# A recurrent layer with 16 gated experts on eight cores: the statistics move to other iterations, and each engine's order within an iteration is new

## The edit

`STATS_ITER` sets the iteration in which a chunk's statistics are taken. Before, the statistics of chunks 24 and later fell into the iterations with k mod 4 = 0 (marking) and 1 (choosing and gates). After, from chunk 28 on, they fall two iterations earlier, into k mod 4 = 2 and 3; chunks 24 to 27 are taken in iterations 8 and 9. The guesses and Newton steps that follow the statistics move with them. The order of the instructions within an iteration of the loop is new on GpSimd, ScalarE, VectorE and TensorE. No instruction is added, removed or resized.

The hunks are, in order: the table, GpSimd, ScalarE (two), VectorE, TensorE (two).

```diff
--- before.py
+++ after.py
@@ -62,7 +62,8 @@
 OUT_ITER = [n + 2 for n in SILU_ITER]
 
 STATS_ITER = [{12: 2, 13: 2, 14: 3, 15: 3, 16: 5, 17: 5, 18: 6, 19: 6,
-               20: 6, 21: 6, 22: 7, 23: 7}.get(j, j // GROUP * GROUP - 16 + j % GROUP // 2)
+               20: 6, 21: 6, 22: 7, 23: 7,
+               24: 8, 25: 8, 26: 9, 27: 9}.get(j, j // GROUP * GROUP - 18 + j % GROUP // 2)
               for j in range(CHUNKS)]
 
 
@@ -638,41 +639,41 @@
                             newton_step(n, i)
 
             for k in range(SETTLED, LAST_ITER):
+                for g in range(GROUPS):
+                    if SILU_ITER[g] == k:
+                        before_silu(g)
                 for g in group_after(k, MARKED):
                     shift_logits(g)
-                if k == FLIP - 2:
-                    low_values()
                 for n in range(LATE_NORMS, len(NORM_GROUPS)):
                     if newton_iter(n, 0) == k:
                         newton_step(n, 0)
-                for g in range(GROUPS):
-                    if SILU_ITER[g] + 1 == k:
-                        product(g)
                 if chunk(k + SQUARE):
                     first_factor(k + SQUARE)
+                if chunk(k - GATE_LAG):
+                    pairs(k - GATE_LAG)
                 for g in range(GROUPS):
                     if SILU_ITER[g] == k:
-                        before_silu(g)
+                        readout(g)
                 for n in range(LATE_NORMS, len(NORM_GROUPS)):
                     if newton_iter(n, 1) == k:
                         newton_step(n, 1)
                 for n in range(LATE_NORMS, len(NORM_GROUPS)):
                     if newton_iter(n, 2) == k:
                         newton_step(n, 2)
-                if chunk(k - GATE_LAG):
-                    pairs(k - GATE_LAG)
-                if flipped(k + TURN):
-                    low_rows(k + TURN)
                 for g in range(GROUPS):
-                    if SILU_ITER[g] == k:
-                        readout(g)
+                    if SILU_ITER[g] + 1 == k:
+                        product(g)
+                for g in range(GROUPS):
+                    if OUT_ITER[g] == k:
+                        output(g)
+                if k == FLIP - 2:
+                    low_values()
                 for g in group_after(k, CHOSEN):
                     unscaled_gates(g)
                 if chunk(k - GATE_LAG):
                     quarters(k - GATE_LAG)
-                for g in range(GROUPS):
-                    if OUT_ITER[g] == k:
-                        output(g)
+                if flipped(k + TURN):
+                    low_rows(k + TURN)
 
 
             readout(G52)
@@ -969,6 +970,8 @@
                     state_high(FLIP)
 
             for k in range(SETTLED, LAST_ITER):
+                if flipped(k + TURN):
+                    high_rows(k + TURN)
                 for m in {FLIP - 3: (0, 1, 2, 3), FLIP - 2: (4, 5)}.get(k, ()):
                     span_op(m)
                 if chunk(k + NORM):
@@ -977,20 +980,18 @@
                     fourths_out(k + PROD4)
                 if flipped(k):
                     error_wide(k)
-                if flipped(k + TURN):
-                    high_rows(k + TURN)
                 error_out(k)
                 product4_out(k + PROD4)
                 if chunk(k + SQUARE):
                     squares_out(k + SQUARE)
+                if flipped(k):
+                    state_high(k + 1)
+                for g in group_after(k, MARKED):
+                    exponent(g)
                 for g in range(GROUPS):
                     if SILU_ITER[g] == k:
                         tanh(g)
-                if flipped(k):
-                    state_high(k + 1)
                 eighths_out(k + PROD4)
-                for g in group_after(k, MARKED):
-                    exponent(g)
                 if chunk(k + SQUARE):
                     turned_squares_out(k + SQUARE)
                 if k == FLIP - 1:
@@ -1568,50 +1569,60 @@
             for k in range(SETTLED, LAST_ITER):
                 routed, finished = group_after(k, CHOSEN), [g for g in range(GROUPS) if SILU_ITER[g] + 1 == k]
                 fresh = [j for j in range(CHUNKS) if STATS_ITER[j] == k]
-                for j in fresh:
-                    statistics(j)
+                marked_now = [j for g in group_after(k, MARKED) for j in range(*GROUP_SPANS[g])]
                 for g in finished:
                     silu(g)
+                for g in routed:
+                    choose(g)
                 fourth_factor(k)
                 residual(k)
                 if chunk(k + SQUARE):
                     masked_gram(k + SQUARE)
                 if k > REORDERED:
                     second_factor(k + PROD4)
-                for g in routed:
-                    choose(g)
                 for n in range(LATE_NORMS, len(NORM_GROUPS)):
                     if STATS_ITER[NORM_GROUPS[n][1] - 1] + 1 == k:
                         guesses(n)
-                for g in routed:
-                    both_sums(g)
                 if chunk(k - GATE_LAG):
                     gate_experts(k - GATE_LAG)
                 top_logits(k)
+                for j in fresh[0:1]:
+                    statistics(j)
+                for g in group_after(k, MARKED):
+                    mark(g)
+                for j in fresh[1:2]:
+                    statistics(j)
+                for g in routed:
+                    both_sums(g)
+                if chunk(k - GATE_LAG - 1):
+                    sum_experts(k - GATE_LAG - 1)
                 for g in routed:
                     denominator(g)
-                for g in group_after(k, MARKED):
-                    mark(g)
-                for j in fresh:
-                    mean_and_variance(j)
-                if chunk(k - GATE_LAG - 1):
-                    sum_experts(k - GATE_LAG - 1)
-                for g in group_after(k, MARKED):
-                    for j in range(*GROUP_SPANS[g]):
-                        replace(j)
+                if not flipped(k):
+                    update(k)
+                for j in marked_now[0:1]:
+                    replace(j)
                 for g in routed:
                     guarded_divisor(g)
+                for j in fresh[0:1]:
+                    mean_and_variance(j)
+                for j in marked_now[1:2]:
+                    replace(j)
                 third_factor(k + PROD4)
-                if not flipped(k):
-                    update(k)
                 if flipped(k + 1):
                     state_low(k + 1)
                 for g in routed:
                     gate_factor(g)
+                for j in marked_now[2:3]:
+                    replace(j)
+                for j in marked_now[3:4]:
+                    replace(j)
+                for g in routed:
+                    one_over_denominator(g)
                 for g in routed:
                     gates(g)
-                for g in routed:
-                    one_over_denominator(g)
+                for j in fresh[1:2]:
+                    mean_and_variance(j)
                 for g in routed:
                     weights_total(g)
 
@@ -2118,19 +2129,19 @@
                     for n in range(4, 6):
                         memory_piece(k, n)
                 beside(k, 0)
-                if k > REORDERED:
-                    fourth_sum(k + PROD4)
                 if not flipped(k):
                     memory_half(k, 0)
                 if not flipped(k):
                     memory_half(k, 1)
+                if k > REORDERED:
+                    fourth_sum(k + PROD4)
                 beside(k, 1)
                 if k > REORDERED:
                     fourth_power(k + PROD4)
                 beside(k, 2)
                 beside(k, 3)
+                errors(k)
                 beside(k, 4)
-                errors(k)
                 beside(k, 5)
                 beside(k, 6)
                 if chunk(k + SQUARE):
@@ -2142,11 +2153,11 @@
                 gradient_half(k, 1)
                 beside(k, 9)
                 product8(k + PROD4)
-                if chunk(k + GRAM):
-                    gram(k + GRAM)
                 beside(k, 10)
                 if chunk(k + SQUARE):
                     turned_squares(k + SQUARE)
+                if chunk(k + GRAM):
+                    gram(k + GRAM)
                 beside(k, 11)
                 product12(k + PROD4)
                 if k == FLIP - 1:
```

## What the kernel has to compute

```python
xn = _layernorm(x)
v = jnp.einsum('bsd,ed->bse', xn, Wkv[d:, :]) + bkv[d:]

def step(W, inp):                      # scan over the 1024 steps
    xt, vt = inp
    y = xt @ W.T
    err = y - vt
    gW = scale * (err.T @ xt)
    return (W - eta * gW, y)
s = scan(step, W0, (xn, v))

probs = softmax(xn @ router_w.T + router_b)
top_p, top_i = jax.lax.top_k(probs, 6)
top_p = top_p / (sum(top_p) + EPS)
gate = zeros.at[rows, top_i].add(top_p)
out = sum over e of (xn @ expert_w[e]) * gate[:, e:e + 1]
out = out / max(sum(gate), EPS) + EPS * sum(top_p)
return x + s * _silu(out)
```

## The kernel as it stood

| quantity | before |
| --- | --- |
| median of 3 runs | 263.93 us (263.51 to 265.24) |
| the profiled execution's own time | 263.97 us |
| its span on the slowest core | 261.9 us |
| spans of the 8 cores | 260.9 to 261.9 us |
| TensorE matmul busy | 249.8 us (95%) |
| VectorE busy | 226.6 us (87%) |
| GpSimd busy | 191.9 us (73%) |
| ScalarE busy | 166.8 us (64%) |
| TensorE weight loads busy | 233.9 us (89%) |

### Profiler output for the unedited kernel

The page is one execution under the profiler, slowest core; times in us unless marked ns, Lnnn a source line. Parts: engine busy times, 40 slices in busy tenths (PEclk is TensorE's granted clock), DMA queues, the critical chain, the costliest instruction groups (busy, mean ns, idle before and its releaser), DMA issues. The chain is left out here.

```text
span 261.9 us, 9625 instructions; the slowest of 8 cores (260.9 to 261.9 us)
## 1 busy us (share of the span) xinstructions
PE 249.8 (95%) x2833; PEld 233.9 (89%) x2833; DVE 226.6 (87%) x1100; ACT 166.8 (64%) x712; POOL 191.9 (73%) x482
## 2 busy tenths in 40 slices
PE   7799999899999999999999999999999999999993
PEld 7679899798999899989998999989898999999782
DVE  3899877986989899998989899989989797888986
ACT  1369486555766666766677676766666776755493
POOL 4147767687689778987698869987699868674863
PEclk9999999999999999999999999999999999999998
DMA  6999700112121321222112220222212222220000
GB/s 169 286 328 334 268 3 3 23 31 51 23 51 25 64 52 24 51 44 50 37 39 43 51 46 20 55 43 51 44 32 42 53 45 50 44 51 3 13 13 20
DMA packets 32515, 17.50 MB, mean 67 GB/s; under 512 B 29008, under 2 KB 31056, under 8 KB 31568
## 3 DMA queue, kind: packets, MB, share of 16 engines
q1 hardware_dynamic: 32464, 16.89, 26.0%
HBM read 9.02 MB, written 1.05 MB: 38 GB/s over the span
## 5 line engine op out<-in xcount | busy, mean ns | idle before, releaser
L1835 PE MATMUL e_bank<-w_hi,xt 128*128 128x256 f16 x480 | 106.0, 273 | 0.0
L1835 PE MATMUL e_bank<-w_lo,xt 128*128 128x256 f16 x240 | 61.9, 273 | 0.0
L512 POOL TENSOR_TENSOR pair<-prod 128x256 f32<-128x256 f32 x62 | 45.0, 726 | 19.8 <-DVE prod L1222 15.6
L1835 PEld LDWEIGHTS e_bank<-w_hi,xt 128*128 128x128 f16 x480 | 53.0, 113 | 1.0
L709 ACT ACTIVATE xs<-x_all,shift,root 128x256 f32<-128x256 f32 x64 | 37.4, 591 | 8.5 <-DVE shift L1070 7.8
L1222 DVE TENSOR_TENSOR prod<-e_bank,gate 128x512 f32<-128x512 f32 x59 | 40.2, 681 | 1.2 <-POOL gate L540 0.7
L486 POOL TENSOR_TENSOR xs<-xs 128x256 f16<-128x256 f32 x52 | 35.2, 677 | 0.0
L777 ACT ACTIVATE m<-power_bank 128x96 f32<-128x96 f32 x63 | 15.7, 250 | 27.9 <-PE power_bank L1727 27.9
L1835 PEld LDWEIGHTS e_bank<-w_lo,xt 128*128 128x128 f16 x240 | 33.2, 139 | 0.1
L499 POOL TENSOR_SCALAR_AFFINE_SELECT s<-m 128x128 f32<-128x128 f32 x64 | 18.9, 296 | 18.9 <-DVE m L1133 18.8
L1812 PE MATMUL t_bank<-err_wide,xs 128*128 128x32 f32 x204 | 28.6, 236 | 0.0
(11 more groups left out here) (186 smaller groups left out, 786.9 us busy)
## 6 DMA issues: line engine op xcount, KB each, us to landing
x_all<-x_rows SPq DMA_DIRECT2D x7, 1024.0 KB, 19.6
out_rows<-z_sum SPq DMA_DIRECT2D x15, 64.0 KB, 1.9
xt<-xs SPq DMA_TRANSPOSE x52, 2.4
x_all<-x_rows SPq DMA_DIRECT2D x2, 256.0 KB, 3.5
x_all<-x_rows SPq DMA_DIRECT2D x1, 512.0 KB, 6.9
w_raw<-experts SPq DMA_DIRECT2D x1, 512.0 KB, 8.2
bias_state<-small SPq DMA_DIRECT2D x1, 104.5 KB, 5.4
out_rows<-z_sum SPq DMA_DIRECT2D x2, 32.0 KB, 1.5
```

The source lines that it names most:

```text
L512: nc.gpsimd.tensor_tensor(pair[:, j % 3].rearrange("p e c -> p (e c)"), prod[:, j % 3, 0:half].rearrange("p e c -> p (e c)"), prod[:, j % ...
L1835: ins = nc.tensor.matmul(bank[:, own, :], x, w[:, own, :], start=(piece == 0), stop=(piece == PIECES - 1), skip_group_check=True)
```

## Timing with the edit

Run time went down by 3.7%.

The changed kernel takes 254.5 us, the median of 4 runs (254.07 to 254.92), against 264.08 us for the kernel before in the same comparison. The ratio is 0.963, 95% interval 0.959 to 0.967: 9.6 us less. The spans of its 8 cores are 250.6 to 252.9 us. Two of these kernels had together three executions of 280 to 290 us in which the cores of one die showed a lower granted clock; the ratios leave them out.

The account below looks back on a forecast made before the run. TensorE was taken to set the loop's pace, about 3.5 us per iteration, except where it waits for VectorE, 6.1 us in all. Recovering 75% gave 263.9 - 4.6 = 259.3 us, other moves zero, range 256.3 to 264.0 us.

Parts of the forecast that it names:

- TensorE waited 6.1 us: Loop over k: TensorE waits for VectorE 3.9 us for the fourth factor and 2.2 us for the state's low part.
- 75% of it, 4.6 us: Share of TensorE's 6.1 us of waits for VectorE counted as recovered, giving 263.9 - 4.6 = 259.3 us.
- the 4.29 us: Interval between errors matmuls in the one iteration of four with routing and two statistics; excess of 0.79 us over 3.50 us.
- The other changes on GpSimd, ScalarE and TensorE: Reordering on these three engines, of work said to be not waited for much; counted as zero.
- no other wait of TensorE comes near it: Among TensorE's waits, none was said to come near the 6.1 us that VectorE's order costs.
- the pace of 3.50 to 3.52 us: Spacing of errors matmuls in the other iterations of the loop, taken as TensorE's own pace of about 3.5 us.
- its floor of 257.8 us: Kernel time with all 6.1 us of waits removed, 263.9 - 6.1; a little less if small other waits close too.
- The strongest way to the other side: Statistics before the third factor delay it and the state's low part: about 27 iterations, 0.3 us each, giving 267.4 us.
- The guesses beside the marking: The guesses now fall into the iteration that marks; may bring back a wait of one or two tenths.
- the choice ahead of the fourth factor: The choice now stands ahead of the fourth factor; may bring back a wait of one or two tenths.
- the errors matmul one piece earlier: Issued one experts piece earlier, it needs the residual sooner; may bring back a wait of one or two tenths.

## Looking back

### Why the prediction was only half right

The main cause of the measured 9.6 us is twofold: TensorE lost two waits, not one. The wait for VectorE was worth 5.2 us by itself. The other was a wait of some 0.08 us in most iterations, of TensorE's weight load for ScalarE's copy, and with VectorE's wait gone it was worth 4.8 us.

**The statistics, and VectorE's order.** The prediction said that one iteration of four was long because VectorE did the routing and two statistics in it, that TensorE waited 6.1 us for this in all, and that 75% of it, 4.6 us, would come back. This held, and nearly in size: of the 6.1 us of waits 0.8 us were left. With the new table and VectorE's new list alone, all other engines as before, the kernel took 259.35 us, 5.2 us less than the 264.58 us beside it. One reading was too simple: the 4.29 us stand in every second group of four only, and the routed iteration of the others takes 3.83 us; why they differ was not looked into. The mechanism needs both halves: with the old table in the changed kernel it took 264.32 us, with VectorE's old list in it 263.79 us, so each half undone takes all of the gain away. The new list puts the statistics behind the experts' gating, where VectorE had waited; the old one has them ahead of the fourth factor, and TensorE waits 8.7 us for that factor with the old list, against 0.6 us in the changed kernel.

**The step that failed: "The other changes on GpSimd, ScalarE and TensorE reorder work that is not waited for much and I count them as zero."** One of them is worth nearly as much as all of the rest. In TensorE's list the squares are now turned ahead of the six gram matmuls and no longer behind them. ScalarE copies the turned squares, and the weight load of the fourth sum needs the copy. Before, the copy ended at 212.38 us and the load started at 212.43 us, 0.12 us behind the load in front of it, where after the change the distance is 0.03 us; the two stood like this in 39 of 51 iterations. This also makes "no other wait of TensorE comes near it" wrong: over 54 iterations the shorter pace is worth 54 x (3.44 - 3.37) = 3.8 us, an estimate from the two traces, but the list of waits shows nearly none of it. From 56 us on it stands there once, with 0.2 us. With the swap alone undone, the changed kernel took 259.8 us, 4.8 us less than the kernel before beside it instead of 9.6 us, and its short iterations were 3.44 us again. With the fourth sum then issued one experts piece later, which covers most of the wait in another way, it took 255.98 us (7.8 us less) and they were 3.38 us. The count of iterations gives 3.8 us and the medians 4.8 us; where the other 1.0 us lies is open. The prediction's zero for the other moves holds as far as it was measured, in sum and without the swap: the changed kernel without the swap (259.80 us) is no faster than the old kernel with VectorE's part alone (259.35 us).

**The floor was an average of what was seen, not of what TensorE needs.** The prediction took the pace of 3.50 to 3.52 us between errors matmuls as TensorE's own, and its floor of 257.8 us takes away the 6.1 us of listed waits and leaves that pace as it was. An engine that is shown as 95% busy could, in iterations without any wait in the list, still run 0.07 us faster; the matmul of the fourth sum is shown as busy for 0.43 us in the kernels with the wait and for 0.36 us in those without it, so the wait was inside its own bar. The changed kernel, at 254.5 us, lies 3.3 us below that floor.

**The parts do not add up, since each hides behind the other.** The swap alone in the kernel before brought 1.4 us, not 4.8 us: TensorE's wait for the fourth factor grew from 3.9 to 5.3 us. VectorE sets the length of a group of iterations as long as the statistics stand in the old place; what TensorE saves is lost at the next factor. Behind VectorE's part the same swap is worth 4.8 us.

**The rivals and small prices.** The strongest way to the other side was that statistics ahead of the third factor would delay two iterations of four by 0.3 us. They did not: two statistics run from 144.31 to 145.04 us and the third factor follows at 145.34 us, in an iteration of 3.37 us. The guesses beside the marking, the choice ahead of the fourth factor and the errors matmul one piece earlier were feared to bring back waits of one or two tenths; the changed kernel has one wait of 0.6 us for the fourth factor in the steady stretch and one of 0.3 us for the residual, and the latter stood in the kernel before with the same 0.3 us.

**A new wait that the prediction did not have.** The gram matmuls wait 2.3 us, three times, for rows transposed by DMA. Those iterations are 4.30, 3.75 and 4.39 us long; above 3.37 us that is 0.93 + 0.38 + 1.02 = 2.3 us, half of the 4.7 us of long iterations that are left. The kernels with GpSimd's and ScalarE's old lists (before, the swap alone, VectorE's part alone) show no such wait on their slowest core, the four with parts of the change undone that keep the new lists show 1.4 to 2.7 us. The transfers themselves are not slower: one takes 2.4 us from issue to landing in the median, before and after, and the longest on a core takes 4.4 to 5.1 us before and 4.2 to 5.1 us after. What changed is how long ahead of its gram matmuls a transposition is issued. In the loop from 66 us on this is 4.5 to 6.7 us before, 5.7 us in the mean, and 4.0 to 6.4 us after, 5.0 us in the mean, so that a slow transfer now comes too late. The longest wait shows it: this transposition was issued at 158.10 us and took 5.1 us, and the gram matmuls started at 163.22 us (timeline of TensorE, changed kernel):

```profile
163.22 0.23 PE L1715 MATMUL gram_bank<-xt 128*128 128x128 f16 x1 [0.86 <-DMA xt<-xs]
```

The shortest distance is 4.5 to 4.9 us in the three kernels with GpSimd's and ScalarE's old lists and 3.7 to 4.0 us in the five with the new ones, whatever the place of the gram matmuls. So the new lists shorten it, by what the runs show; TensorE's earlier errors matmul goes with them in all five and was not separated. The likely place in them is that GpSimd now writes the low halves of the rows at the end of its list instead of in the middle; no run put this one place back. Some cores of the changed kernel have nearly none of the wait: the core with a span of 250.6 us lists 0.2 us.

### What to carry to other kernels

When engines meet at semaphores in every iteration, the shortest interval between two instances of the same matmul is not yet the engine's own pace. Look at each weight load whether the copy that it needs ended just before it started and whether it follows the load in front of it late (0.12 us here, against 0.03 us), and then try another order: a wait of less than 0.1 us in most iterations left one entry of 0.2 us in the list, and without it the kernel was 4.8 us faster. Work that is not urgent belongs both into the iteration with room and behind the operations that the bounding engine waits for; here, with all other parts of the change in place, either half alone brought nothing. A part that brings little alone (1.4 us) can be worth 4.8 us once the engine that paces it is relieved, so parts are best tried on top of each other. And work that an off-path engine does later shortens the time that a transfer has to land: here the slowest core lost 2.3 us to that.

### What the runs showed of the hardware

VectorE's small operations with two inputs in SBUF are not always small. In the changed kernel with the old table of the statistics, in the long iteration of 4.38 us, one of 128x4 took 0.55 us and the next 0.38 us (timeline of VectorE):

```profile
142.92 0.55 DVE L1270 SCALAR_TENSOR_TENSOR denom<-sums 128x4 f32<-128x4 f32 x1
143.50 0.38 DVE L1277 SCALAR_TENSOR_TENSOR bound<-denom,sums 128x4 f32<-128x4 f32 x1
```

GpSimd ran at the same time (its timeline, the same stretch):

```profile
142.72 0.73 POOL L512 TENSOR_TENSOR pair<-prod 128x256 f32<-128x256 f32 x1
143.40 0.46 POOL L571 TENSOR_TENSOR z_sum<-sg,x_all 128x128 f32<-128x128 f32 x1
```

The first ends at 143.47 us, with GpSimd's 143.45, the second at 143.88 us, with GpSimd's 143.86. With VectorE's old list in the changed kernel the first of them started while GpSimd was idle and took 0.14 us, and in the changed kernel the second takes 0.16 us in the groups where it meets a GpSimd operation of 0.20 us. So by estimate some 0.4 + 0.2 us of VectorE's time in that iteration are this overlap; how much of it TensorE waited for is not shown. The changed kernel has the overlap too, with 0.34 to 0.40 us for the first of them. The Trainium skill, page "SBUF — State Buffer", section "SBUF: two separate sides", says that VectorE and GpSimd share a pair of ports that one of them holds for a whole instruction, and that a VectorE operation with two SBUF inputs is among those held off, when GpSimd's reads SBUF; the trace agrees, as the operations end within 0.02 us of GpSimd's. A prediction of VectorE's load in such an iteration has to count it.

The granted clock was 1.00 in every stretch of 16 us between 60 and 236 us, before and after, so no part of the difference comes from TensorE's clock, which stood at the higher of its two levels (2.4 GHz).
